# Tokens in runs of four per partition, and router gates stored without a transpose

## Chip, cores and metric

The kernel runs on one core of a Trainium2 chip. The metric is the device time of one execution in microseconds (us), median over several runs.

## The reference

Two blocks on x of shape (2, 512, 128) in float32, with two context matrices of 77 rows. First, cross-attention with 16 heads of 64: layer norm of x (twice), queries from x, keys and values from the context, softmax, output projection, added to x. Then a mixture of 8 experts with the best 2 per token:

```python
logits = x @ Wg + bg
probs = softmax(logits)
top_v, top_i = top_k(probs, 2)
top_v = top_v / (top_v.sum(-1) + 1e-6)
combine = sum_k top_v[k] * onehot(top_i[k], 8)
for e in range(8):
    h = silu(x @ W1[e] + b1[e]) * (x @ W3[e] + b3[e])
    out = out + combine[..., e:e+1] * (h @ W2[e] + b2[e])
x = x + out          # x of this block is layer-normed on the way in
```

## The kernel before

The 1024 tokens are handled as T = 8 token tiles of 128 rows, four (TB) for each half of the batch. Each engine has a program of its own, written out by hand, and they meet at semaphores. The order of the work on an engine or a DMA queue is therefore the order of the code of its block.

**Attention** (to about 75 us). SP's queue loads x in two parts, then the projection weights, the expert weights W2 (all of them) and zeros for three scratch tensors in DRAM. PE computes scores per token tile, DVE and ACT the softmax, POOL multiplies by the reciprocal row sum (L529), PE transposes and multiplies (L1418, L1436). The result is x2; its normed form is xf.

**Routing** (about 60 to 90 us). DVE finds the two best experts of each token and PE counts ranks, so that each (token, k) pair gets a slot in one of NT = 23 tiles of 128 slots; a tile belongs to one expert. xf is stored to xf_scratch in three groups of token tiles (4, 2 and 2; L442). The first FULL = 5 expert tiles are filled from the first 6 token tiles, so that experts can start early; the others follow when all are ranked (idx_ok). The row numbers of the tokens come from a table row_of (L499), made by POOL.

**Experts** (77 to 150 us). For each tile j: POOL gathers its 128 rows of xf_scratch by an indirect DMA (L572, tiles 1 to 22), PE transposes them (L1362), ACT copies (L739), PE multiplies with W1 and W3 (L1375), ACT takes silu (L750), DVE adds a bias and multiplies (L1095), PE multiplies with W2 (L1388), DVE adds b2 into y_sb (L1104), and POOL scatters the 128 rows to y_scratch (L581, tiles 0 to 20). POOL's order is gather(j + 8), scatter(j). After scatter(15) POOL gathers the gates of the last two tiles (L596) and then builds eight diagonal matrices of gates for the second half (L604). W1 and W3 of a tile are fetched by SP (expert_weights, L423 to L430) into a ring of 4; SP waits until the tile four back has used its slot (lin_mm), reads the expert's number, and issues two loads of 256 KB.

The gates: DVE computes gate_w [128 tokens, 2, 8] after tile 7 (L1107 to L1115, gate_ok). PE transposes it after tile 9 (L1499), DVE copies it to gateT after tile 10 (L1134, gateT_ok), and SP stores it, between the weights of tile 13 and tile 14 (L449 to L453), to gate_scratch in the order of the tokens.

**The end** (from 150 us). The last two tiles (DIRECT) are not scattered: DVE makes from a table of token numbers (iota_n, L543) and the gathered gates a 128x1024 matrix for each (back_to, L1045, placed in DVE's order after the tiles 18 and 19), and PE multiplies (L1402). The other results are read back: when all scatters have landed (y_st), SP reads the first half of the tokens from y_scratch (L460, two loads, one for each k) and ACT's queue the second half (L771). The first half is weighted on ACT and DVE (L776, L1141), the second by PE with the diagonals (L1510). DVE and ACT write the sums (L1145, L778), and SP (L463) and ACT's queue (L780) store them.

In all of this, token tile t and partition p hold token t * 128 + p:

```python
x_v = x.rearrange("b (t p) d -> p (b t) d", p=P)
out_rows = out.rearrange("b (t p) d -> p (b t) d", p=P)
```

Of the kernel before, what the change touches and what calls it, by code (L numbers as in the profile page):

```python
# [27 lines left out]
P = 128  # L28
BANK = 512
# [5 lines left out]
def build(nc, x, ctx_in, w_q, w_kv, w_out, gamma, beta, w_g, b_g, w_1, b_1, w_3, b_3, w_2, b_2, out):  # L35
# [18 lines left out]
    with ctx:  # L54
# [136 lines left out]
        gateT = sb("gateT", [K * T, P])  # L191
# [95 lines left out]
        gateT_mm = sem("gateT_mm")  # L287
        gateT_ok = sem("gateT_ok")
# [87 lines left out]
        out_rows = out.rearrange("b (t p) d -> p (b t) d", p=P)  # L376
        OWN_AT = [psum[:, RANK_BANK, :], psum[:, 6, :]]
        GATE_AT = psum[0:K * T, RANK_BANK, 0:P]
# [12 lines left out]
        def _(sp):  # L391
            x_v = x.rearrange("b (t p) d -> p (b t) d", p=P)
            sp.dma_start(x_sb[:, 0:TB, :], x_v[:, 0:TB, :]).then_inc(ld["x0"], 16)
            sp.dma_start(wkv_sb[:, 0:INNER], w_kv[:, 0:INNER]).then_inc(ld["wk"], 16)
            sp.dma_start(wq_sb, w_q[:, :]).then_inc(ld["wq"], 16)
            sp.dma_start(x_sb[:, TB:T, :], x_v[:, TB:T, :]).then_inc(ld["x1"], 16)
# [11 lines left out]
            for k in range(K):  # L408
                for t in groups[2]:
                    row = k * (N + P) + t * P  # L410
                    sp.dma_start(xf_dram[row:row + P, :], zero_rows[:, :]).then_inc(zero_st, 16)
# [20 lines left out]
            for n, g in enumerate(groups):  # L432
                if n == 2:
                    sp.wait_ge(eid_1_ok, 1)
                    for j in range(WR):
                        expert_weights(j)
                sp.wait_ge(xf_ok, g.stop)
                if n == 2:
                    sp.wait_ge(zero_st, 16 * K * len(g))
                for k in range(K):  # L440
                    row = k * (N + P) + g.start * P
                    sp.dma_start(xf_dram[row:row + len(g) * P, :].rearrange("(t p) d -> p t d", p=P),  # L442
                                 xf[:, g.start:g.stop, :]).then_inc(xf_st[n // 2], 16)

            for j in range(WR, NT):
                if j == FULL:
                    sp.wait_ge(eid_ok, 1)
                elif j == 2 * FULL + 4:
                    sp.wait_ge(gateT_ok, 1)  # L449
                    for k in range(K):  # L450
                        row = k * (N + P)
                        sp.dma_start(gate_dram[row:row + N, :].rearrange("(t p) o -> t (p o)", p=P),
                                     gateT[k * T:(k + 1) * T, :]).then_inc(gate_st, 16)  # L453
                expert_weights(j)
# [3 lines left out]
            for k in range(K):  # L458
                row = k * (N + P)
                sp.dma_start(y_back[:, k, 0:TB, :],  # L460
                             y_dram[row:row + BANK, :].rearrange("(t p) d -> p t d", p=P)).then_inc(back[0][k], 16)
            sp.wait_ge(o_ok, 1)
            sp.dma_start(out_rows[:, 0:TB, :], xn[:, 0:TB, :]).then_inc(stored, 16)  # L463
# [3 lines left out]
        def _(pool):  # L467
# [11 lines left out]
            def other_constants():  # L479
# [19 lines left out]
                pool.iota(row_of[:, :, :], pattern=[[P, T], [N + P, K]], base=-PAD_ROW, channel_multiplier=1,  # L499
# [23 lines left out]
            for t in range(T):  # L523
# [9 lines left out]
                if t == 0:  # L533

                    later = slice(TB, T)
                    pool.wait_ge(st_free, slot[("xnT", 2)] + 1)
                    pool.tensor_scalar(xn_hi[:, later, :], xnT[:, later, :], 1.0, 1.0, ALU.mult, ALU.mult).then_inc(xn_split, 1)
                    pool.wait_ge(xn_split, 1)
                    pool.tensor_tensor(xn_lo[:, later, :], xnT[:, later, :], xn_hi[:, later, :].bitcast(F32),
                                       ALU.subtract).then_inc(xn_ok[2], 1)  # L540
                elif t == 2:
                    pool.wait_ge(st_free, slot[("vo", len(vo_groups) - 1)] + 1)
                    pool.iota(iota_n, pattern=[[1, N]], base=0, channel_multiplier=0,  # L543
                              allow_small_or_imprecise_dtypes=True).then_inc(iota_n_ok, 1)
# [46 lines left out]
            def gather_gates():  # L591

                pool.wait_ge(gate_st, 16 * (1 + K))
# [23 lines left out]
        def _(act):  # L617
# [151 lines left out]
            for k in range(K):  # L769
                row = k * (N + P) + BANK  # L770
                act.dma_start(y_back[:, k, TB:T, :],  # L771
                              y_dram[row:row + BANK, :].rearrange("(t p) d -> p t d", p=P)).then_inc(back[1][k], 16)
# [7 lines left out]
            act.dma_start(out_rows[:, TB:T, :], xn[:, TB:T, :]).then_inc(stored, 16)  # L780

        @block.vector
        def _(dve):
# [340 lines left out]
            for j in range(2, NT + 1):  # L1124
# [3 lines left out]
                if j == 3:  # L1128
                    direct_tokens()
                elif j == FULL + 3:  # L1130
                    gates()
                elif j == FULL + 6:
                    dve.wait_ge(gateT_mm, 1)
                    dve.tensor_copy(gateT[:, :], GATE_AT).then_inc(gateT_ok, 1)  # L1134
                elif NT - AFTER <= j < NT - AFTER + DIRECT:
                    back_to_tokens(j - NT + AFTER)
# [11 lines left out]
        def _(pe):  # L1148
# [342 lines left out]
            for j in range(3, NT + 1):  # L1491
# [5 lines left out]
                if j == FULL + 5:  # L1497
                    pe.wait_ge(gate_ok, 1)
                    pe.transpose(GATE_AT, gate_w[:, :, :].rearrange("p k t -> p (k t)"), ident[:, :]).then_inc(gateT_mm, 1)  # L1499
            pe.wait_ge(gateT_ok, 1)  # L1500
# [39 lines left out]
```

## Time and profile before

| | |
|---|---|
| median of 3 runs | 162.56 us (162.53 to 163.21) |
| the profiled execution's own time | 163.61 us |
| its span in the profile | 161.9 us |
| PE busy | 146.7 us (91%), 1217 matmuls |
| DVE / ACT / POOL busy | 103.0 (64%) / 76.9 (47%) / 85.6 us (53%) |
| moved by DMA | 24.50 MB, 23821 packets, 16713 of them of 512 B to 2 KB |

The page of the profile gives one execution. Busy shares are averages over all stages; the chain that ended last is followed back from the last instruction, at each step to what released it. "issue" in it is time in which the engine waited for nothing that the profile shows; what released a step is inferred. The DMA share is that of 16 DMA engines; it can be above 1 where their packets overlap.

### The profile page before, as it was taken

To read this page: it belongs to the slowest core of one execution; us is meant where nothing else is said; L and a number is where in the kernel's file an instruction comes from. 1 tells how busy PE (TensorE), PEld (TensorE's weight loads), DVE (VectorE), ACT (ScalarE), POOL (GpSimd) and SP (SyncE) were. 2 spreads that over 40 slices of the span, in tenths; PEclk is the share of its full clock that TensorE was granted. 3 is DMA by queue.
4 is the path that set the end of the run, shared out by engine and by line. 5 is a ranking of instruction groups with operands and counts; after the bars stand their busy time and mean duration, and the time that the engine had idled before them with its cause. 6 is when DMAs were issued, how large, how long until landed. Compare 5 with 4: busy or idle time off the path is not lost.

```text
span 161.9 us, 4080 instructions
## 1 busy us (share of the span) xinstructions
PE 146.7 (91%) x1217; PEld 137.4 (85%) x1217; DVE 103.0 (64%) x318; ACT 76.9 (47%) x214; POOL 85.6 (53%) x106
## 2 busy tenths in 40 slices
PE   6988896999999999897899898999997999999980
PEld 6977785779998999886778798999997999999970
DVE  0536699989899967987769764364633635665030
ACT  3078356857464694730633336335343445352031
POOL 3640002948553685304810897777777777987000
PEclk9999999999999999999999999999999999999999
DMA  4999895030000004038770298767337998401364
GB/s 145 315 311 290 218 163 92 6 107 26 2 2 4 0 0 130 18 108 265 238 216 12 65 313 300 249 186 256 117 115 231 344 324 278 133 20 49 116 159 130
DMA packets 23821, 24.50 MB, mean 151 GB/s; under 512 B 2525, under 2 KB 16713, under 8 KB 23801
## 3 DMA queue, kind: packets, MB, share of 16 engines
q1 hardware_dynamic: 20608, 20.57, 43.0%
q0 software_dynamic: 1440, 2.82, 5.9%
q10 hardware_dynamic: 1753, 0.87, 2.0%
q8 instruction: 10, 0.16, 0.5%
q14 instruction: 10, 0.08, 0.1%
HBM read 19.91 MB, written 4.33 MB: 150 GB/s over the span
## 4 chain that ended last, share of the span: by engine, by line
PE 54%; POOL 13%; DVE 10%; ACT 9%; issue 8%; DMA 3%; ACTq 1%; POOLq 0%; DVEq 0%
PE psum L1375 15%; PE psum L1436 8%; PE psum L1388 7%; POOL y_scratch L581 6%; PE psum L1418 5%; PE psum L1185 4%; POOL early L604 3%; DMA y_back<-y_scratch 3%; POOL g_room L572 2%; PE psum L1151 2%; PE psum L1153 2%; PE psum L1152 2%; DVE prob L848 2%; DVE negmax L843 2%; ACT g_room L650 2%
## 5 line engine op out<-in xcount | busy, mean ns | idle before, releaser
L1375 PE MATMUL psum<-probT,w 128*128 128x128 f32 x368 | 45.6, 277 | 2.8 <-issue 1.4
L1375 PEld LDWEIGHTS psum<-probT,w 128*128 128x128 f32 x368 | 43.0, 192 | 4.0 <-issue 2.1
L750 ACT ACTIVATE prob<-psum,bias_col 128x128 f32<-128x128 f32 x92 | 26.3, 368 | 37.8 <-PE psum L1375 37.8
L1095 DVE SCALAR_TENSOR_TENSOR probT<-psum,bias_col,prob 128x128 f32<-128x128 f32 x92 | 26.0, 344 | 28.1 <-ACT prob L750 27.4
L572 POOL DMA_INDIRECT g_room<-xf_scratch,idx x22 | 22.2, 1010 | 19.2 <-DVE idx L1029 7.6
L529 POOL TENSOR_TENSOR prob<-prob,rowsum 128x1232 f32<-128x1232 f32 x8 | 18.0, 2252 | 23.6 <-DVE rowsum L839 23.6
L1388 PE MATMUL psum<-w,probT 128*128 x184 | 25.1, 279 | 0.2
L1388 PEld LDWEIGHTS psum<-w,probT 128*128 128x128 f32 x184 | 22.6, 191 | 0.8 <-issue 0.6
L1436 PE MATMUL psum<-vo,probT 128*128 128x128 f32 (+1 forms) x160 | 19.3, 276 | 0.0
L1436 PEld LDWEIGHTS psum<-vo,probT 128*128 128x128 f32 (+1 forms) x160 | 18.5, 192 | 0.0
L581 POOL DMA_INDIRECT y_scratch<-xnT,out_row x16 | 15.8, 986 | 4.7 <-issue 4.1
L690 ACT ACTIVATE probT<-psum 128x512 f32<-128x512 f32 (+1 forms) x24 | 10.9, 493 | 9.0 <-PE psum L1418 8.9
L843 DVE TENSOR_REDUCE negmax<-psum 128x16 f32<-128x1232 f32 x8 | 11.5, 1432 | 3.2 <-PE psum L1153 3.2
L848 DVE TENSOR_TENSOR prob<-psum,negmax 128x1232 f32<-128x1232 f32 x8 | 11.5, 1441 | 0.3
L1418 PE MATMUL psum<-ident,prob 128*128 128x128 f32 x80 | 11.3, 276 | 0.4 <-ACT vo L690 0.4
L836 DVE TENSOR_REDUCE rowsum<-prob 128x16 f32<-128x1232 f32 x8 | 11.3, 1418 | 0.3 <-ACT prob L673 0.3
L673 ACT ACTIVATE prob<-prob 128x1232 f32<-128x1232 f32 x8 | 9.8, 1228 | 2.9 <-DVE prob L848 2.9
L739 ACT ACTIVATE probT<-psum 128x128 f32<-128x128 f32 x23 | 6.7, 291 | 8.3 <-PE psum L1354 6.4
L1185 PE MATMUL psum<-ident 128*128 128x128 f32 x47 | 8.8, 356 | 1.6 <-POOL ident L470 1.6
L1151 PE MATMUL psum<-g_room,xn_hi 128*128 128x512 f32 (+1 forms) x24 | 9.1, 379 | 1.3 <-ACT xnT L626 1.3
L1418 PEld LDWEIGHTS psum<-ident,prob 128*128 128x128 f32 x80 | 8.7, 140 | 1.2 <-issue 0.6
L1185 PEld LDWEIGHTS psum<-ident 128*128 128x128 f32 x47 | 7.7, 189 | 1.6 <-POOL ident L470 1.6
(185 smaller groups left out, 209.8 us busy)
## 6 DMA issues: line engine op xcount, KB each, us to landing
w<-in_L_ffn_W_dram SPq DMA_DIRECT2D x54, 256.0 KB, 4.6
early<-in_L_xattn_W_kv_dram SPq DMA_DIRECT2D x2, 512.0 KB, 6.1
y_scratch<-zero_rows SPq DMA_DIRECT2D x2, 512.0 KB, 8.2
x_sb<-in_x_dram SPq DMA_DIRECT2D x2, 256.0 KB, 4.8
early<-in_L_xattn_W_q_dram SPq DMA_DIRECT2D x1, 512.0 KB, 5.9
early<-in_L_xattn_W_out_dram SPq DMA_DIRECT2D x1, 512.0 KB, 8.5
early<-in_L_ffn_b_dram SPq DMA_DIRECT2D x1, 512.0 KB, 5.1
xf_scratch<-xf SPq DMA_DIRECT2D x2, 256.0 KB, 2.6
```

The lines of the kernel that those rows point to most:

```text
L529: pool.tensor_tensor(prob[:, t % NP_, :].rearrange("p (h m) -> p h m", h=H), prob[:, t % NP_, :].rearrange("p (h m) -> p h m", h=H), rowsu ...
L572: pool.indirect_dma_start(xg[:, j % GR, :], None, xf_dram[:, :], bass.IndirectOffsetOnAxis(ap=idx[:, j:j + 1], axis=0)).then_inc(xg_ok[j % ...
L581: pool.indirect_dma_start(y_dram[:, :], bass.IndirectOffsetOnAxis(ap=rows_of[:, j:j + 1], axis=0), y_sb[:, j % YR, :], None).then_inc(y_st ...
L750: act.activation(silu[:, j % 2, c, :], psum[:, 2 * (j % 2), c * P:(c + 1) * P], ACT.Silu, bias=bias_col[:, 0, bass.ds(expert, 1), c]).then ...
L843: dve.tensor_reduce(negmax[:, t, :], scores(t), AX.X, ALU.max, negate=True).then_inc(s_dve, 1)
L848: dve.tensor_tensor(heads(t), scores(t), negmax[:, t, :].rearrange("p (h o) -> p h o", o=1).broadcast_to([P, H, M]), ALU.add).then_inc(s_s ...
L1095: dve.scalar_tensor_tensor(out=hT[:, j % 2, c, :], in0=psum[:, 2 * (j % 2) + 1, c * P:(c + 1) * P], scalar=bias_col[:, 1, bass.ds(expert[j ...
L1185: pe.transpose(psum[:, bank, 0:P], ident[:, :], ident[:, :])
L1375: ins = pe.matmul(psum[:, 2 * (j % 2) + a, c * P:(c + 1) * P], w13[:, j % WR, a, c * P:(c + 1) * P], xt[:, j % XR, :], start=True, stop=True)
L1388: ins = pe.matmul(Y_AT[j % 2], hT[:, j % 2, c, :], w2[:, bass.ds(expert[j], 1), c, :].rearrange("p e d -> p (e d)"), start=(c == 0), stop= ...
L1418: ins = pe.transpose(bank[0:rows(c), k * P:(k + 1) * P], prob[:, t % NP_, c * P:c * P + rows(c)], ident[:, :])
L1436: ins = pe.matmul(bank[:, 0:P], probT[0:rows(c), t % 2, c, :], vo[0:rows(c), t // TB, c, :], start=(c == 0), stop=(c == CH - 1))
```

## The change

Within each half of the batch, token tile t and partition p now hold token 4 * p + t. A partition's four rows follow each other in memory, in x, in the three scratch tensors and in the result, so loads and stores of whole halves have rows of 2 KB (of 1 KB for a group of two tiles of xf) where they had rows of 512 bytes. The two tables of token numbers, row_of and iota_n, follow. The gates of a partition are then in the order of memory too, in runs of four: gate_w is stored as it is, in four stores of 128 rows with 16 bytes each. The transpose on PE, the copy on DVE, their buffer and two semaphores go, and SP waits for gate_ok where it waited for gateT_ok.

```diff
-        out_rows = out.rearrange("b (t p) d -> p (b t) d", p=P)
+        out_rows = out.rearrange("b (p t) d -> p b t d", p=P)
+
+        def rows_of_half(dram, k, half):
+            row = k * (N + P) + half * BANK
+            return dram[row:row + BANK, :].rearrange("(p t) d -> p t d", p=P)
+
-            x_v = x.rearrange("b (t p) d -> p (b t) d", p=P)
-            sp.dma_start(x_sb[:, 0:TB, :], x_v[:, 0:TB, :]).then_inc(ld["x0"], 16)
+            x_v = x.rearrange("b (p t) d -> p b t d", p=P)
+            sp.dma_start(x_sb[:, 0:TB, :], x_v[:, 0, :, :]).then_inc(ld["x0"], 16)
...
-                    row = k * (N + P) + t * P
-                    sp.dma_start(xf_dram[row:row + P, :], zero_rows[:, :]).then_inc(zero_st, 16)
+                    sp.dma_start(rows_of_half(xf_dram, k, t // TB)[:, t % TB, :], zero_rows[:, :]).then_inc(zero_st, 16)
...
-                    row = k * (N + P) + g.start * P
-                    sp.dma_start(xf_dram[row:row + len(g) * P, :].rearrange("(t p) d -> p t d", p=P),
+                    sp.dma_start(rows_of_half(xf_dram, k, g.start // TB)[:, g.start % TB:g.start % TB + len(g), :],
                                  xf[:, g.start:g.stop, :]).then_inc(xf_st[n // 2], 16)
...
                 elif j == 2 * FULL + 4:
-                    sp.wait_ge(gateT_ok, 1)
+                    sp.wait_ge(gate_ok, 1)
                     for k in range(K):
-                        row = k * (N + P)
-                        sp.dma_start(gate_dram[row:row + N, :].rearrange("(t p) o -> t (p o)", p=P),
-                                     gateT[k * T:(k + 1) * T, :]).then_inc(gate_st, 16)
+                        for half in range(B):
+                            sp.dma_start(rows_of_half(gate_dram, k, half).rearrange("p t o -> p (t o)"),
+                                         gate_w[:, k, half * TB:(half + 1) * TB]).then_inc(gate_st, 16)
                 expert_weights(j)
...
             for k in range(K):
-                row = k * (N + P)
-                sp.dma_start(y_back[:, k, 0:TB, :],
-                             y_dram[row:row + BANK, :].rearrange("(t p) d -> p t d", p=P)).then_inc(back[0][k], 16)
+                sp.dma_start(y_back[:, k, 0:TB, :], rows_of_half(y_dram, k, 0)).then_inc(back[0][k], 16)
             sp.wait_ge(o_ok, 1)
-            sp.dma_start(out_rows[:, 0:TB, :], xn[:, 0:TB, :]).then_inc(stored, 16)
+            sp.dma_start(out_rows[:, 0, :, :], xn[:, 0:TB, :]).then_inc(stored, 16)
...
-                pool.iota(row_of[:, :, :], pattern=[[P, T], [N + P, K]], base=-PAD_ROW, channel_multiplier=1,
+                pool.iota(row_of[:, :, :].rearrange("p (b t) k -> p b t k", b=B), pattern=[[BANK, B], [1, TB], [N + P, K]],
+                          base=-PAD_ROW, channel_multiplier=TB,
...
-                    pool.iota(iota_n, pattern=[[1, N]], base=0, channel_multiplier=0,
+                    pool.iota(iota_n.rearrange("p (b t q) -> p b t q", b=B, t=TB), pattern=[[BANK, B], [1, TB], [TB, P]],
+                              base=0, channel_multiplier=0,
...
-                elif j == FULL + 6:
-                    dve.wait_ge(gateT_mm, 1)
-                    dve.tensor_copy(gateT[:, :], GATE_AT).then_inc(gateT_ok, 1)
...
-                if j == FULL + 5:
-                    pe.wait_ge(gate_ok, 1)
-                    pe.transpose(GATE_AT, gate_w[:, :, :].rearrange("p k t -> p (k t)"), ident[:, :]).then_inc(gateT_mm, 1)
-            pe.wait_ge(gateT_ok, 1)
```

ACT's reads of y_scratch and its store change in the same way as SP's, the second load of x as the first, and POOL's wait before the gather of gates counts five stores in place of three.

SP's queue around the gate store, before the change: the weights of the tiles 12 and 13, the store, the weights of tile 14 (w is the ring of W1 and W3).

```order
L427 TENSOR_LOAD eid [waits lin_mm]
L427 ISA x2
L429 ISA
L429 DMA w<-in_L_ffn_W_dram 128x512 x2
L452 DMA gate_scratch<-gateT 8x128 [waits gateT_ok]
L452 DMA gate_scratch<-gateT 8x128
L427 TENSOR_LOAD eid [waits lin_mm]
L427 ISA x2
L429 ISA
L429 DMA w<-in_L_ffn_W_dram 128x512 x2
```

The same place with the change:

```order
L427 TENSOR_LOAD eid [waits lin_mm]
L427 ISA x2
L429 ISA
L429 DMA w<-in_L_ffn_W_dram 128x512 x2
L451 DMA gate_scratch<-gate_w 128x4 [waits gate_ok]
L451 DMA gate_scratch<-gate_w 128x4 x3
L427 TENSOR_LOAD eid [waits lin_mm]
L427 ISA x2
L429 ISA
L429 DMA w<-in_L_ffn_W_dram 128x512 x2
```

The store stays at its place; it waits for another semaphore and has four DMAs for two.

PE between the W2 product of tile 9 and the W1 product of tile 11, before the change (w is W1 or W2, probT the buffer that also holds xt and hT):

```order
L1388 ISA [waits h_ok]
L1388 MATMUL psum<-w,probT 128x128
L1499 MATMUL psum<-ident,gate_w 16x128 [waits gate_ok]
L1368 TENSOR_LOAD eid
L1368 ISA x2
L1375 MATMUL psum<-probT,w 128x128 [waits silu_ok,w_ok3,xt_ok]
```

The same place with the change:

```order
L1382 ISA [waits h_ok]
L1382 MATMUL psum<-w,probT 128x128
L1362 TENSOR_LOAD eid
L1362 ISA x2
L1369 MATMUL psum<-probT,w 128x128 [waits silu_ok,w_ok3,xt_ok]
```

The transpose of the gates is gone; everything else stands in its old order. On DVE the copy L1134 is gone in the same way.

## Rows read from the trace of the kernel before

**Rows 1.** The page: busy time of the engines, and the chain's shares by engine

```profile
PE 146.7 (91%) x1217; PEld 137.4 (85%) x1217; DVE 103.0 (64%) x318; ACT 76.9 (47%) x214; POOL 85.6 (53%) x106
PE 54%; POOL 13%; DVE 10%; ACT 9%; issue 8%; DMA 3%; ACTq 1%; POOLq 0%; DVEq 0%
```

**Rows 2.** The chain in order of time: start us, us, what

```profile
122.68 0.30 DVEq L1089
...
151.54 5.00 DMA y_back<-y_scratch
```

**Rows 3.** Timeline of POOL: start us, us, engine, line, operation, idle before

```profile
95.95 1.02 POOL L572 DMA_INDIRECT g_room<-xf_scratch,idx  x1 [0.19 <-issue]
...
138.18 5.12 POOL L604 TENSOR_SCALAR early<-ident,gate_w 128x128 f32<-128x128 f32 x8
...
140.54 1.60 POOL L604 TENSOR_SCALAR early<-ident,gate_w 128x128 f32<-128x128 f32 x2
...
143.48 1.05 POOL L581 DMA_INDIRECT y_scratch<-xnT,out_row  x1 [0.17 <-issue]
...
148.67 0.97 POOL L581 DMA_INDIRECT y_scratch<-xnT,out_row  x1 [0.30 <-issue]
```

**Rows 4.** Timeline of DVE, the gates, the matrices back_to, and tile 20

```profile
109.74 0.19 DVE L1114 TENSOR_TENSOR gate_w<-expo,den 128x16 f32<-128x16 f32 x1
...
140.78 0.90 DVE L1045 TENSOR_SCALAR early<-early,token_of,slot_gate 128x1024 f32<-128x1024 f32 x1
...
143.57 0.80 DVE L1045 TENSOR_SCALAR early<-early,token_of,slot_gate 128x1024 f32<-128x1024 f32 x1
...
146.17 0.28 DVE L1104 TENSOR_TENSOR xnT<-psum,early 128x128 f32<-128x128 f32 x1
```

**Rows 5.** SP's queue: its wait (us, times, longest), then its timeline

```profile
SPq L452 <- DVE gateT L1134: 5.8, 1, 5.8
...
110.98 0.81 SPq L429 DMA_DIRECT2D w<-in_L_ffn_W_dram  x2
117.63 0.68 SPq L452 DMA_DIRECT2D gate_scratch<-gateT  x2
...
119.31 1.77 SPq L429 DMA_DIRECT2D w<-in_L_ffn_W_dram  x2
```

**Rows 6.** Timeline of PE, the W1 and W3 products of tiles 10, 11, 13, 14

```profile
111.08 1.95 PE L1375 MATMUL psum<-probT,w 128*128 128x128 f32 x16
...
113.97 1.95 PE L1375 MATMUL psum<-probT,w 128*128 128x128 f32 x16
...
119.55 1.95 PE L1375 MATMUL psum<-probT,w 128*128 128x128 f32 x16
...
123.41 2.02 PE L1375 MATMUL psum<-probT,w 128*128 128x128 f32 x16 [0.91 <-issue]
```

**Rows 7.** Stretches: length, busy times, PE clock, DMA share, GB/s (weights; read; store)

```profile
72.00:73.50 1.50, 0.88 (x15) 0.64 (x14) 1.14 (x7) 0.00 (x0) 0.00 (x0) 1.00 0.97 310
93.00:94.00 1.00, 0.92 (x8) 0.95 (x9) 0.96 (x6) 0.00 (x0) 1.00 (x1) 1.00 0.93 358
152.00:156.00 4.00, 3.99 (x35) 3.69 (x33) 0.00 (x0) 1.28 (x4) 0.00 (x0) 1.00 0.95 262
153.50:154.50 1.00, 1.00 (x11) 1.00 (x10) 0.00 (x0) 0.07 (x1) 0.00 (x0) 1.00 1.15 342
...
159.50:161.00 1.50, 0.00 (x0) 0.00 (x0) 0.00 (x0) 0.00 (x0) 0.00 (x0) 1.00 0.99 285
```

**Rows 8.** Timeline of PE, the products of the two direct tiles

```profile
151.18 3.74 PE L1402 MATMUL psum<-xnT,early 128*128 128x128 f32 x32
```

**Rows 9.** Timeline of the start, the statistics of x and the first key products

```profile
4.21 0.87 DVE L798 BATCH_NORM_STATS2 stats<-x_sb 128x6 f32<-128x128 f32 x4 [4.21 <-DMA x_sb<-in_x_dram]
...
7.45 2.44 PE L1219 MATMUL psum<-ctxT,early 128*128 128x154 f32 x16
```

**Rows 10.** Timeline of POOL, the normalization of token tile 3, after the number table

```profile
41.16 2.25 POOL L529 TENSOR_TENSOR prob<-prob,rowsum 128x1232 f32<-128x1232 f32 x1 [1.35 <-DVE rowsum L839]
```

**Rows 11.** DMA issues: queue, times, median us from issue to landing

```profile
slot_gate<-gate_scratch,idx POOLq DMA_INDIRECT x2, 3.1
```

More of the change, by code:

```diff
@@ L190, in build @@
         gate_w = sb("gate_w", [P, K, T])
-        gateT = sb("gateT", [K * T, P])
         base_e = sb("base_e", [P, (T - FIRST) * E])
@@ L286, in build @@
         gate_ok = sem("gate_ok")
-        gateT_mm = sem("gateT_mm")
-        gateT_ok = sem("gateT_ok")
         gate_st = sem("gate_st")
@@ L374, in y_bank @@
             return psum[:, Y_OWN[t], 0:P] if t in Y_OWN else stage_bank(("y", t))[:, 0:P]
-        out_rows = out.rearrange("b (t p) d -> p (b t) d", p=P)
+        out_rows = out.rearrange("b (p t) d -> p b t d", p=P)
+        def rows_of_half(dram, k, half):
+            row = k * (N + P) + half * BANK
+            return dram[row:row + BANK, :].rearrange("(p t) d -> p t d", p=P)
         OWN_AT = [psum[:, RANK_BANK, :], psum[:, 6, :]]
-        GATE_AT = psum[0:K * T, RANK_BANK, 0:P]
         AFTER = 4
@@ L391, in _ @@
         def _(sp):
-            x_v = x.rearrange("b (t p) d -> p (b t) d", p=P)
-            sp.dma_start(x_sb[:, 0:TB, :], x_v[:, 0:TB, :]).then_inc(ld["x0"], 16)
+            x_v = x.rearrange("b (p t) d -> p b t d", p=P)
+            sp.dma_start(x_sb[:, 0:TB, :], x_v[:, 0, :, :]).then_inc(ld["x0"], 16)
             sp.dma_start(wkv_sb[:, 0:INNER], w_kv[:, 0:INNER]).then_inc(ld["wk"], 16)
             sp.dma_start(wq_sb, w_q[:, :]).then_inc(ld["wq"], 16)
-            sp.dma_start(x_sb[:, TB:T, :], x_v[:, TB:T, :]).then_inc(ld["x1"], 16)
+            sp.dma_start(x_sb[:, TB:T, :], x_v[:, 1, :, :]).then_inc(ld["x1"], 16)
             sp.dma_start(wkv_sb[:, INNER:2 * INNER], w_kv[:, INNER:2 * INNER]).then_inc(ld["wv"], 16)
@@ L591, in gather_gates @@
             def gather_gates():
-                pool.wait_ge(gate_st, 16 * (1 + K))
+                pool.wait_ge(gate_st, 16 * (1 + K * B))
                 for n in range(DIRECT):
@@ L769, in _ @@
             for k in range(K):
-                row = k * (N + P) + BANK
-                act.dma_start(y_back[:, k, TB:T, :],
-                              y_dram[row:row + BANK, :].rearrange("(t p) d -> p t d", p=P)).then_inc(back[1][k], 16)
+                act.dma_start(y_back[:, k, TB:T, :], rows_of_half(y_dram, k, 1)).then_inc(back[1][k], 16)
             act.wait_ge(gate_ok, 1)
@@ L779, in _ @@
             act.wait_ge(o_ok_2, 1)
-            act.dma_start(out_rows[:, TB:T, :], xn[:, TB:T, :]).then_inc(stored, 16)
+            act.dma_start(out_rows[:, 1, :, :], xn[:, TB:T, :]).then_inc(stored, 16)
         @block.vector
```

## Prediction

> **What bounds the kernel now.** I read the page first, then the chain of waits in order of time, then the timeline of the engines that the chain names, and last the rates of the DMA engines in the stretches that the change touches.
>
> The page gives PE 91% busy and 54% of the chain, and POOL only 53% busy [rows 1]. That is an average over stages. In order of time the chain passes from DVE to POOL at 123.0 us and stays there until the last scatters; then come the read of y_scratch (151.54, 5.00 us) [rows 2], eight matmuls, one ACT copy and the store. So the last 39 us have another bound than the middle.
>
> Is the step at 123 real? POOL's timeline says that it had been saturated since 95.95 us: gathers and scatters follow each other with 0.30 us between them (0.19 and 0.30 in the first and last row of these) [rows 3]. The last scatter starts at 148.67, while its tile was ready at 146.17 + 0.28 = 146.45 [rows 4]. POOL is 2.2 us late. **The moment at which y_scratch is complete is set by POOL alone**; PE only has to be ready before the read lands. It is: its last product over the two direct tiles runs from 151.18 for 3.74 us, to 154.92 [rows 8], and the read that it needs next lands at 156.54 (151.54 + 5.00) [rows 2].
>
> **The change, part by part.**
>
> *Gates without a transpose: PE and SP.* PE loses one transpose; it delays the next tile by 0.10 us (2.89 from 111.08 to 113.97, where the two tiles to 119.55 take 2.79 each) [rows 6]. The larger thing is on SP. Its queue sits 5.8 us in the wait for gateT, between the weights of expert tile 13 (issued at 110.98) and those of tile 14 (119.31 for 119.8) [rows 5]. The weights of tile 14 land so late that PE stands idle 0.91 us and starts at 123.41 in place of 119.55 + 2.79 = 122.34 [rows 6]: 1.07 us late. In the changed order SP waits for gate_ok instead: DVE finished the gates at 109.93 (109.74 + 0.19) [rows 4], before SP arrives at 111.79 (110.98 + 0.81). Four stores at 0.34 us each, as the two now, take 1.4 us (issue could cost more for 128 rows than for 8; at twice as much it is 2.8), and reading the expert number about 1.0 us (118.31 to 119.31) [rows 5]. So the weights of tile 14 are issued at 114.2 to 115.6 and land within 4.1 us (119.31 to 123.41), by 118.3 to 119.7, over 2.5 us before 122.34. PE and all that follows it run some **1.2 us earlier** (1.07 + 0.10). What is this worth at the end? Nothing by itself, since POOL sets the last scatter and PE had 1.6 us in hand there. The DVE copy of gateT (0.27 us) is covered too.
>
> *What the earlier PE collides with.* POOL builds eight gate diagonals from 138.18 to 143.30. Seven take 0.59 us, one takes 0.43 us more: the pair from 140.54 lasts 1.60 [rows 3], and in it DVE runs the 128x1024 comparison, at 140.78 for 0.90 us [rows 4]. The second such comparison, at 143.57, just misses the diagonals and meets a scatter, which takes 1.05 in place of 0.98: 0.07 us lost. Both move 1.2 us forward, to about 139.6 and 142.4, and now both lie inside the diagonals. POOL loses 0.43 more and regains 0.07: **+0.36 us**, all of it on the path, since five scatters stand behind. From both sides: 0 if the second falls between two diagonals, +0.8 (its whole duration) if POOL is held throughout.
>
> *y_scratch read back: 512-byte rows become 2 KB rows.* The four reads (1.05 MB) run from 152 to 156 at 262 GB/s on average, 342 at best [rows 7]. The changed read has the exact form of a weight load (128 partitions, 2 KB each, 256 KB in one piece), and those run at 310 GB/s in the first 1.5 us after a silent stretch and at 358 later [rows 7]. With these rates: 465 KB in 1.5 us, the other 584 KB in 1.63 us, 3.13 us in place of 4.0: **-0.9 us**. Bounds: 0 (342 GB/s in the middle is near the weights' 358, so the slow edges may be latency that stays), and -1.3 for the weights' rate per busy engine, 358 / 0.93 = 385 GB/s, from the first packet on (2.7 us). I take the value between, since it has the start-up of a like transfer in it. PE does not take the gain back: its first eight matmuls on y_back can end by about 155.9, and the last read lands at about 156.54 - 0.9 + 0.36 = 156.0.
>
> *Result stored in 2 KB rows.* 524 KB, at 285 GB/s on the plateau [rows 7]. No row shows a 2 KB write to memory. One end: no gain. The other: the weights' 358 GB/s, 1.46 in place of 1.84 us. The engines are fully busy in the store (share 0.99) and yet move less than the weights do at 0.93, so the time goes into the rows and not into waiting; I take **-0.4 us**.
>
> *Input loads.* x moves in a quarter of the packets, and may land some tenths earlier. DVE normalizes it from 4.21 on, but PE comes out of its warm-up only for the first key product at 7.45 [rows 9] and wants the normalized x after it. Gain 0; if that cover were gone, some 0.3 us would show.
>
> *xf stores, zeros, numbering.* The stores of xf are earlier than the gathers' other condition (POOL waits for the index, not for them), the zero stores keep their 512-byte rows. The same 23 slots are filled, with other tokens in them; every gather and scatter keeps 128 rows of 512 bytes. The table of 1024 numbers gets three dimensions; POOL idles 1.35 us behind it, before its next normalization [rows 10]. 0, as long as the table takes under 1.35 us more.
>
> **Sum.** +0.36 - 0.9 - 0.4 = -0.94 us. The profiled execution took 163.61 us (span 161.9 and 1.7 around it), so it would take 162.67; the median of the runs lies 1.05 below the profiled one, at 162.56. Predicted: **161.6 us**. About 0.5% (0.8 us) is what a measurement of this kernel can tell from no change; the forecast is just beyond it.
>
> **Rivals.**
>
> *1. The read and the store are not bound by row size.* For: 342 GB/s in the middle of the read; its edges may be start-up. Against: the store's plateau of 285 at full share. Then only +0.36 remains, or up to 0.5 less: 162.4 to 162.9, no change. The Trainium skill's page "DMA: Bandwidth & Descriptors", section Specifications, holds that 512 bytes already suffice for line rate; by that the longer rows bring nothing and the time is that of this rival. The plateau of 285 beside the weights' 358 speaks against it, the 342 for it. Chance 0.25.
>
> *2. The second comparison does not hit POOL.* DVE's order moves less, or the comparison still waits for the gathered gates (the second gather lands at about 140.2, 3.1 us [rows 11] after 137.1). Then -1.3: 161.3 us. Chance 0.14.
>
> *3. POOL is not the bound; PE's 1.2 us come through.* For: the chain names a DVE step just ahead of 123.0. Against: POOL's unbroken cadence. Then about -0.94 - 1.2: 160.4 us. Chance 0.04.
>
> *4. Slower: the gate stores hold up the rings.* The change writes 2048 gates as 512 rows of 16 bytes in place of 16 rows of 512, on SP's queue ahead of the weights of tile 14. If each of the four occupied the DMA engines for some 3 us one after the other (what a gather of 128 single gates takes to land, 3.1 us [rows 11]), they would end at about 124, the weights would land at 128 and PE would be 6 us late, 5 us more than now. PE's room at the end would take some 2 of that, less the gains: about 164.5 us. It decides once the four hold the rings beyond about 119, 1.8 us each. Against: the 128 rows of 4 bytes in the same gather are small work beside its fixed latency, and four DMAs overlap. The same page and section says that under 512 bytes a DMA reads, changes and writes back; no run here shows such a cost by itself, and in the direction of that rule lies this rival. Chance 0.05.
>
> **How the numbers follow.** Forecast 0.52, rivals 0.25, 0.14, 0.04, 0.05. The forecast's own range is 161.1 to 162.2 (its bounds on read, store and collision, not all at once). With rival 1 above and rival 2 below, the range is 160.9 to 162.9 us. Faster by over 0.5% means under 161.75: 0.33 of the forecast's 0.52, rivals 2 and 3: 0.51. Slower by over 0.5%: rival 4 and a little: 0.06. Within: 0.43.
>
> **What would show it.** In the changed profile: no wait of SP at the gate store, no idle PE at tile 14, PE's last direct product ending near 153.7; the weights' cadence unbroken. POOL unchanged in time up to 138.2, then diagonals of about 5.55 us, last scatter at about 149.0. The read of y_scratch in about 3.1 us of traffic, the store with a plateau over 330 GB/s. I am wrong if the diagonals stay at 5.1 us (rival 2), if the read's landing stays at 5.0 us after its issue (rival 1), if the last scatter moves forward by a microsecond (rival 3), or if PE waits longer at tile 14 than before (rival 4).

## Result, and the profile after

The changed kernel takes 161.94 us (median, 161.1 to 162.85), beside 162.72 us for the kernel before in the same session: ratio 0.9952, 95% interval 0.9933 to 0.9972, or -0.8 us. Predicted were 161.6 us (-0.94) in a range of 160.9 to 162.9.

The profiled execution has a span of 159.4 us and its own time is 161.19 us. The page answers to [rows 1] with a PE that lost one matmul and 1.6 us of busy time (most of this comes from a slow start of the first trace, see below: in the kernel before, profiled again, PE is busy for 145.4 us):

```profile
PE 145.1 (91%) x1216; PEld 135.6 (85%) x1216; DVE 102.9 (65%) x317; ACT 76.7 (48%) x214; POOL 85.9 (54%) x106
```

SP's queue at the gate store, beside [rows 5] (start us, us, what):

```profile
110.82 1.84 SPq L451 DMA_DIRECT2D gate_scratch<-gate_w  x4
113.57 5.50 SPq L429 DMA_DIRECT2D w<-in_L_ffn_W_dram  x6
```

The wait of 5.8 us is gone, the four stores take 1.84 us, and the weights of tile 14 leave at 113.57 instead of 119.31. PE, beside [rows 6], keeps its cadence of 2.79 us through tile 14 (start us, us, what):

```profile
118.35 1.95 PE L1369 MATMUL psum<-probT,w 128*128 128x128 f32 x16
121.14 1.95 PE L1369 MATMUL psum<-probT,w 128*128 128x128 f32 x16
123.92 1.95 PE L1369 MATMUL psum<-probT,w 128*128 128x128 f32 x16
```

Timeline of POOL, beside [rows 3]:

```profile
136.69 5.56 POOL L603 TENSOR_SCALAR early<-ident,gate_w 128x128 f32<-128x128 f32 x8
142.42 1.04 POOL L580 DMA_INDIRECT y_scratch<-xnT,out_row  x1 [0.17 <-issue]
...
147.60 0.97 POOL L580 DMA_INDIRECT y_scratch<-xnT,out_row  x1 [0.30 <-issue]
```

Timeline of DVE, the two comparisons, beside [rows 4]:

```profile
138.48 1.12 DVE L1042 TENSOR_SCALAR early<-early,token_of,slot_gate 128x1024 f32<-128x1024 f32 x1
...
141.22 0.88 DVE L1042 TENSOR_SCALAR early<-early,token_of,slot_gate 128x1024 f32<-128x1024 f32 x1
```

Both comparisons (138.48 to 139.60 and 141.22 to 142.10) now lie inside the diagonals (136.69 to 142.25), and these take 5.56 us for 5.12. The end of the chain, beside [rows 2]:

```profile
150.38 4.44 DMA y_back<-y_scratch
154.87 1.17 PE psum L1500 x8
156.06 0.60 ACT xn L775
```

Two stretches with the rates of read and store (last columns: granted clock, DMA share, GB/s), beside [rows 7]:

```profile
152.50:153.50 1.00, 0.07 (x1) 0.00 (x0) 0.00 (x0) 0.22 (x1) 0.00 (x0) 1.00 1.04 399
...
157.50:158.50 1.00, 0.00 (x0) 0.00 (x0) 0.00 (x0) 0.00 (x0) 0.00 (x0) 1.00 1.02 385
```

The plateau of the read is at 399 GB/s where it was at 342, that of the store at 385 where it was at 285, at a share of busy DMA engines that is lower in the read (1.04 beside 1.15) and about the same in the store (1.02 beside 0.99). The bytes and the queues are the same in both kernels; e3, e10 and e4 below change nothing but the size of these rows and show the same rates.

**A shift that the change did not make.** The new trace is 1.1 us early long before any changed operation matters: POOL's first normalization starts at 26.14, and in the trace of before at 27.22. The kernel before, profiled again (e1), starts it at 26.20. The difference arises in the first 8 us. Sixteen warm-up transposes of PE, in the timeline of the kernel before, first trace:

```profile
4.03 3.62 PE L1185 MATMUL psum<-ident 128*128 128x128 f32 x16
```

The same in e1:

```profile
4.06 2.61 PE L1185 MATMUL psum<-ident 128*128 128x128 f32 x16
```

And in the changed kernel:

```profile
4.40 2.26 PE L1179 MATMUL psum<-ident 128*128 128x128 f32 x16
```

3.62 us for 16 is 0.23 us for each; the eleven matmuls that the changed kernel's trace has in 5.00 to 6.00 take some 0.1 us each. PE leaves its slow pace at about 8 us in the one trace and at 5 to 5.5 us in the others, the start of everything behind it moves with it, and the column of the granted clock reads 1.00 in all three. So one profile against one profile overstates the gain, and from here on stages are compared by their lengths and not by their times from the start.

**Lengths of the last stages** (us), worked out from the timelines of each trace: from the start of the diagonals to the start of the last scatter; from SP's issue of the read to the last landing (the start of the chain's step "DMA y_back" and its length, less SP's issue); from there to ACT's issue of its store; from that issue to the end of the span. SP issues its store a little earlier than ACT; the last column is from SP's issue to the end.

| trace | diagonals to last scatter | read | landing to ACT's store | ACT's store to end | SP's store to end |
|---|---|---|---|---|---|
| before, first | 10.49 | 5.51 | 1.86 | 3.50 | 3.64 |
| before, again (e1) | 10.52 | 5.52 | 1.86 | 3.36 | 3.60 |
| change | 10.91 | 4.86 | 1.87 | 2.71 | 3.07 |
| change, again (e2) | 10.93 | 4.96 | 2.68 | 2.39 | 3.61 |

The first two columns are the prediction's collision (+0.42) and its read (-0.65). The third is equal except in e2, of which below (1.87 in e4, e5, e6 and e9 too). The store is the fourth column, -0.65 to -0.8. The last column says -0.5 to -0.6 for the same store; the difference is that SP's half leaves 0.36 us ahead of ACT's in the change and 0.14 or 0.24 us ahead in the traces of before. In e2 it leaves 1.2 us ahead, so there neither column can be set beside the others. Between last scatter and SP's issue of the read lie 2.36 us in all four. Together, from the diagonals to the end, the kernel before takes 23.72 and 23.62 us, the change 22.71 and, in e2, 23.32.

### The profile page after: what moved, and what is told of

The parts are those of the page before. It is cut to its first block, busy times and chain, and to the rows that moved or that the text cites. A ratio compares the mean times of both kernels' runs of the same rounds, so it can differ in the third digit from the quotient of the medians.

```text
span 159.4 us, 4078 instructions
## 1 busy us (share of the span) xinstructions
PE 145.1 (91%) x1216; PEld 135.6 (85%) x1216; DVE 102.9 (65%) x317; ACT 76.7 (48%) x214; POOL 85.9 (54%) x106
## 4 chain that ended last, share of the span: by engine, by line
PE 49%; DVE 13%; POOL 10%; ACT 9%; DMA 8%; issue 7%; ACTq 1%; POOLq 1%; DVEq 0%
PE psum L1369 13%; PE psum L1430 8%; PE psum L1382 6%; PE psum L1412 5%; POOL early L603 3%; DMA g_room<-xf_scratch,idx 3%; DMA y_back<-y_scratch 3%; PE psum L1145 2%; PE psum L1147 2%; PE psum L1146 2%; DMA ctx_sb<-in_ctx_dram 2%; POOL y_scratch L580 2%; POOL expo L556 2%; DVE prob L845 2%; POOL g_room L571 2%
## 5 line engine op out<-in xcount | busy, mean ns | idle before, releaser
L1145 PE MATMUL psum<-g_room,xn_hi 128*128 128x512 f32 (+1 forms) x24 | 9.1, 378 | 1.3 <-ACT xnT L625 1.3
L1179 PE MATMUL psum<-ident 128*128 128x128 f32 x47 | 7.5, 316 | 1.6 <-POOL ident L467 1.6
L1147 PE MATMUL psum<-g_room,xn_hi 128*128 128x512 f32 (+1 forms) x24 | 8.5, 355 | 0.0
```

The source lines that it names most:

```text
L1145: pe.matmul(dst, w_h, m_h, start=True, stop=False)
L1147: return pe.matmul(dst, w_h, m_l, start=False, stop=True)
```

## Experiments

All times are ratios to the kernel before, run between them on the same chip; e1 to e4 form one session (163.02 us for the kernel before), e5 to e7 a second (162.87), e8 to e10 a third, on another chip (162.90). Between kernels of different sessions the ratios are compared, not the times.

**e1 and e2: both kernels once more,** under the conditions of the others.

> The kernel before, once more, for its trace. Theory S (start): the executions of one kernel differ by up to 1.4 us because PE's matmuls run at the slow pace (0.21 us a transpose) for a time that differs from run to run; then this trace has another moment of the change of pace than 7.9 us, and the time of POOL's first normalization (27.22 before) moves with it by the same amount, while everything from there to the end keeps its length within 0.2 us. Rival: the start is the same in all executions of this kernel (27.2) and the 1.08 us by which the changed kernel's trace is earlier there belongs to the change. Time against before: 1.000.

> The changed kernel, once more. Theory S: the first normalization on POOL does not lie at 26.14 again but anywhere between 25.9 and 27.3, as in the kernel before; from there on the parts repeat: diagonals 5.5 us (5.12 before), read of y_scratch landing 4.8 us after ACT's first issue (5.5 before), store issue to end of span 2.7 us (3.5 before). Rival: the early start repeats, within 0.1 us. Ratio to before 0.993 to 0.997.

Measured: e1 0.9981 (0.9958 to 1.0004), e2 0.9956 (0.9930 to 0.9982). A label of its own for the same kernel moves the ratio by 0.2%, within its interval; e2 repeats the result. e2's trace brought the first thing that nobody had forecast. The timeline of PE in it:

```profile
148.53 3.74 PE L1396 MATMUL psum<-xnT,early 128*128 128x128 f32 x32
154.07 3.17 PE L1500 MATMUL psum<-y_back,early 128*128 128x128 f32 x16 [1.80 <-DMA y_back<-y_scratch]
```

The stretches behind (the granted clock is the third column from the right):

```profile
154.00:155.00 1.00, 0.93 (x8) 0.96 (x8) 0.20 (x1) 0.95 (x4) 0.00 (x0) 1.00 0.47 178
155.00:156.00 1.00, 0.92 (x6) 0.73 (x6) 0.97 (x5) 0.00 (x0) 0.00 (x0) 0.72 0.00 0
156.00:157.00 1.00, 1.00 (x6) 0.94 (x5) 0.66 (x1) 0.00 (x0) 0.00 (x0) 0.50 0.00 0
```

PE had finished its direct products 1.80 us before the read landed; soon after it resumed, the granted clock fell to 0.50 (1.2 GHz). The sixteen last products take 3.17 us; in the first trace of the change, after 1.09 us of idle time and with the clock at 1.00, they take 2.37. That is the 0.8 us in the third column of the table.

**e3: the 2 KB rows of the read alone.**

```diff
-                             y_dram[row:row + BANK, :].rearrange("(t p) d -> p t d", p=P)).then_inc(back[0][k], 16)
+                             y_dram[row:row + BANK, :].rearrange("(p t) d -> p t d", p=P)).then_inc(back[0][k], 16)
```

and the same in ACT's reads.

> The kernel before with only the four reads of y_scratch in 2 KB rows; the rows of the two halves come back in another order than they were scattered, so the result holds other tokens' sums. Theory: the read's part (issue to last landing) shrinks from 5.5 to 4.85 us, diagonals 5.1, last scatter unchanged relative to the first gather after the index; time -0.6 us (0.996). Rival (rows do not matter): 5.4 us or more, time 1.000.

Measured: 0.9981 (0.9956 to 1.0006), no more than e1. But its profile is not that of a read without value. The last read lands some 5.0 us after SP's issue (5.52 in e1), and in the middle it runs at 399 GB/s, with nothing changed but its rows:

```profile
153.00:154.00 1.00, 1.00 (x11) 1.00 (x11) 0.00 (x0) 0.01 (x1) 0.00 (x0) 1.00 1.04 399
```

What it also shows is an execution in which PE fell behind. Its timeline of PE at tile 14, where the stall of [rows 6] is left in this kernel:

```profile
123.10 2.78 PE L1375 MATMUL psum<-probT,w 128*128 128x128 f32 x16 [1.84 <-issue]
```

The stretches behind it, granted clock third from the right:

```profile
124.00:125.00 1.00, 1.00 (x8) 1.00 (x7) 0.00 (x0) 0.64 (x3) 0.69 (x2) 0.59 0.99 266
125.00:126.00 1.00, 1.00 (x7) 1.00 (x6) 0.00 (x0) 0.51 (x2) 0.70 (x2) 0.50 1.03 391
126.00:127.00 1.00, 1.00 (x7) 1.00 (x7) 0.96 (x4) 0.28 (x1) 0.69 (x2) 0.50 1.07 414
127.00:128.00 1.00, 1.00 (x8) 1.00 (x8) 0.27 (x2) 0.00 (x0) 0.91 (x1) 0.71 0.75 236
```

The weights of tile 14 came 1.84 us late here (0.91 in the first trace, 1.16 in e1), the clock fell to 0.50 for two us, and PE ran some 2 us behind. Its direct products end at 156.24 (152.50 + 3.74), after the read, so PE and not the read released the end in this execution. So this run shows that the read is shorter, and decides nothing about what that is worth at the end; it was repeated without the stall as e10. It does say what the stall can cost, and the change takes that away.

**e4: the 2 KB rows of the store alone.**

```diff
-            sp.dma_start(out_rows[:, 0:TB, :], xn[:, 0:TB, :]).then_inc(stored, 16)
+            sp.dma_start(out.rearrange("b (p t) d -> p b t d", p=P)[:, 0, :, :], xn[:, 0:TB, :]).then_inc(stored, 16)
```

and the same for ACT's.

> The kernel before with only the two stores of the result in 2 KB rows, in which the result's rows stand in another order. Theory: from ACT's store issue to the end of the span 2.7 us in place of 3.5, time -0.7 us (0.996). Rival: the two differ by the plateau alone (385 against 285 GB/s), 0.5 us less; or nothing, if the end of the span hangs on the latency of a write to memory.

Measured: 0.9949 (0.9926 to 0.9972), which is 0.3% or 0.5 us below e1 of the same session, just at the edge of what the two intervals can tell apart. From SP's store to the end of the span: 3.17 us (e1: 3.60); from ACT's: 2.73 (e1: 3.36). A stretch of 1 us in the middle of the read, which has its old rows here, and one in the middle of the store:

```profile
152.50:153.50 1.00, 1.00 (x12) 1.00 (x11) 0.00 (x0) 0.16 (x1) 0.00 (x0) 1.00 1.16 341
158.00:159.00 1.00, 0.00 (x0) 0.00 (x0) 0.00 (x0) 0.00 (x0) 0.00 (x0) 0.62 1.02 385
```

The read is where it was, the store has the 385 GB/s of the change. By itself the new store brings as much as the whole change does in that session (e2), within intervals of 0.25% on both sides. That fits a collision that takes back most of what the read brings (+0.42 and -0.65 in the table).

**e5: the stall of SP alone,** removed in the kernel before by storing the gates two tiles later, when they have long been ready.

```diff
-                elif j == 2 * FULL + 4:
+                elif j == 2 * FULL + 6:
```

> The kernel before, transpose and all, with the gate store two tiles further back in SP's queue (before the weights of tile 16). It takes away SP's stall and nothing else. Theory (POOL bounds the end, and an earlier PE only makes DVE's second comparison fall on the diagonals): PE is not idle at tile 14, its last direct product ends 1.1 us earlier, the diagonals take 5.55 in place of 5.12 us, the last scatter starts 0.35 us later, time +0.3 us (1.002). Rival (PE's 1.1 us count): time -0.7 us or more (0.996).

Measured: 1.0031 (1.0006 to 1.0056), slower by little more than its interval. PE's cadence is unbroken (118.75, 121.54, 124.33), the diagonals take 5.58 us, the way to the last scatter 10.94 us: exactly the collision. PE's microsecond by itself brings nothing.

Whether the collision alone makes this kernel slower is not shown. In the profiled execution (162.53 us) the way from the diagonals to the end of the span is 23.81 us, only 0.1 to 0.2 more than before: with PE out of the way earlier, the two stores leave further apart (0.54 us), and ACT's takes 3.10 us to the end. And seven of the twelve executions have a granted clock of 0.981 to 0.989, as a mean over the whole execution, where one of the seventeen of the kernel before in that session has; their median is 163.27 us. The three at 0.992 and 0.993 have a median of 162.44, the two at 0.997 and 0.998 took 163.14 and 163.37. In the traces of e2, e3 and e10, with means of 0.985 to 0.989, the clock fell while PE still had products to do. So a PE that is done earlier, waits longer and then runs at the lower clock is a rival to the collision for the 0.3%, and no run separates them.

**e6: the collision alone,** removed from the changed kernel by placing the two comparisons two tiles later in DVE's order.

```diff
-        AFTER = 4
+        AFTER = 2
```

> The changed kernel with the two 128x1024 comparisons on DVE two tiles later (after the tiles 20 and 21), past the diagonals. Theory: diagonals 4.7 us in place of 5.56, the last scatter starts 0.8 us earlier after the first gather behind the index, and the time is 0.7 us under the change's. Rival (each POOL instruction is slow for another reason, or POOL is not the bound): diagonals stay at 5.5, or they shrink and the end does not move.

Measured: 0.9917 (0.9893 to 0.9941), 161.39 us, 0.35 to 0.4% or about 0.6 us less than the change (0.9952; 0.9956 in e2). The way from the diagonals to the last scatter is 10.12 us, and the diagonals take the bare time, as POOL's timeline shows:

```profile
136.71 4.68 POOL L603 TENSOR_SCALAR early<-ident,gate_w 128x128 f32<-128x128 f32 x8
```

0.88 us less for the two comparisons (5.56 to 4.68), 0.44 for each, 0.79 of it left at the last scatter, since the comparisons now lie beside scatters (two of them take 1.05 and 1.11 us for 0.98 and 0.97); and 0.42 from the diagonals to the end of the span (22.29 us beside 22.71).

**e7 and e8: is it POOL's order that sets the end?** The diagonals are wanted only when y_scratch has been read back; in both kernels they stand ahead of the last five scatters. e7 is the changed kernel, e8 the kernel before, each with them behind:

```diff
                 if j == NT - AHEAD:
                     gather_gates()
-                    gate_diagonals()
+            gate_diagonals()
```

> The changed kernel with POOL's eight diagonals after the last scatter in place of before the last five. Theory (POOL's own order sets when y_scratch is complete): the scatters then wait for DVE's tiles, the last one starts at tile 20's result, 2 us earlier than in the change, the diagonals are built while the read is under way, and the time falls by 1.5 to 2.2 us against the change (ratio to before about 0.984). Rival (something else releases the read, such as the landing of DMAs already queued): under 0.5 us.

> The kernel before, with POOL's eight gate diagonals made after the last scatter instead of after scatter(15), as e7 had it in the changed kernel. Theory: in e7 the end belonged to PE (its direct products ran without a gap into the last sixteen products at 152.85), so what the change is worth on top of this order is PE's 1.1 us (SP stall and transpose gone) plus the faster store (0.75), while the read has time in hand: about 1.85 us above e7's 159.56, so 161.4 us, ratio to the kernel before about 0.991. Rival A: the change is worth here what it was worth in the old order, 0.8 us: 160.4 us. Rival B: read, store and PE add up, 0.65 + 0.75 + 1.1 = 2.5 us: 162.1 us. The profile should show idle PE at tile 14 of about 1 us, diagonals of 4.68 us after the last scatter, SP's read issued near 148, and PE without a gap before its last products.

Measured: e7 0.9795 (0.9774 to 0.9817), 159.56 us; e8 0.9929 (0.9895 to 0.9964), 161.75 us. e7 is the best kernel of this study, 1.6% or about 2.5 us under the change. In its timeline POOL waits for DVE again before its last scatters and PE goes from its direct products into the last ones without a gap; the bound of the end has passed from POOL to PE. POOL:

```profile
142.03 1.29 POOL L580 DMA_INDIRECT y_scratch<-xnT,out_row  x1 [0.95 <-DVE xnT L1101]
144.82 0.96 POOL L580 DMA_INDIRECT y_scratch<-xnT,out_row  x1 [1.50 <-DVE xnT L1101]
145.83 4.68 POOL L603 TENSOR_SCALAR early<-ident,gate_w 128x128 f32<-128x128 f32 x8
```

And PE:

```profile
149.28 3.74 PE L1396 MATMUL psum<-xnT,early 128*128 128x128 f32 x32
152.85 1.95 PE L1500 MATMUL psum<-y_back,early 128*128 128x128 f32 x16
```

In this order the change is worth 1.34% or 2.2 us (0.65 more or less by the two intervals), close to three times as much as in the old one. PE's earlier time now counts: the last products start at 152.85 in e7 and at 154.20 in e8, 1.35 us apart, and 1.57 by lengths (POOL's first normalization starts at 26.35 in e7 and at 26.13 in e8). Of this, 1.42 us are PE's idle time at tile 14 in e8 (0.91 in the first trace) and 0.1 the transpose. From ACT's store to the end it is 2.44 us in e7 and 2.68 in e8. Together that is 1.8 us, the theory's sum (1.85), though with more of it on PE and less on the store than the theory had. Rival A of e8 (0.8 us again) has fallen; between the theory and rival B (2.5) the interval of the times does not decide.

**e9: does idle time of PE at the end cost the median?** The changed kernel with nine transposes more between the direct products and the last ones.

```diff
             for n in range(DIRECT):
                 own_rows(n)
+            warm_up(9, 0)
             pe.wait_ge(diag_ok, 1)
```

> The changed kernel, with nine extra transposes on PE (about 1.0 us at the fast pace, into a PSUM bank that is free by then) between its direct products and the wait for the read of y_scratch. Theory: in some executions the change leaves PE idle so long before its last products (1.80 us in e2) that its granted clock falls (0.72, then 0.50) and the last products take 3.17 us in place of 2.37; with the extra work the idle time is under 1 us, the clock stays at 1.00 to the end, the slow executions vanish: median 0.2 to 0.5 us under the change's (e2: 162.13), ratio about 0.993 to 0.9945, and a profile with last products of about 2.4 us. Rival A: the fall of the clock is rare or its loss lies beside the DVE half of the output: no difference, 0.9956 again. Rival B: the extra transposes still run when the read lands and push the last products back: 0 to 0.3 us slower than the change.

Measured: 0.9954 (0.9930 to 0.9978), the same as e2. The timeline of PE has what the edit wanted, an idle time of 0.73 us and last products of 2.37 us; the granted clock stays at 1.00 until they are done:

```profile
152.32 1.15 PE L1179 MATMUL psum<-ident 128*128 128x128 f32 x9
154.19 2.37 PE L1501 MATMUL psum<-y_back,early 128*128 128x128 f32 x16 [0.73 <-DMA y_back<-y_scratch]
```

Yet the median is 161.93 us, and the slowest of its twelve executions (162.9) is as slow as e2's. Rival A holds. The single executions say more: of the twenty of the change, five have a mean granted clock of 0.983 to 0.987 (e2's trace has 0.985), and their median is 161.80 us; the seven that took 162.3 us or more all have 1.000. Of e9's twelve none is under 0.995. So the edit takes the fall away, and the fall is not what makes an execution of the change slow. What sets the spread of some 1.5 us was not tried by an experiment; the start of the traces (above) shows one source of 1.1 us.

**e10: the read alone, without the stall:** e3's edit on top of e5's.

> The kernel of e5 (gate store moved behind the weights of tile 15, so that no SP stall is left) with the four reads of y_scratch in rows of 2 KB as in e3; the stored rows and the rest stay as they were, so that the tokens that are added up are not each other's. In e3 the idle PE at tile 14 was followed by a granted clock of 0.5 to 0.7 and the gain of the read was not to be seen; here nothing makes PE wait there. Theory: the read lands 0.65 us earlier after its issue (4.4 to 4.6 us in place of 5.0 to 5.1), all of it on the path: e5's 163.22 less 0.65, 162.6 us, ratio about 0.9985. Rival A: the read is worth nothing at the end (PE or DVE bound there): 163.2 us, 1.003. Rival B: the read is worth the 0.9 us of the prediction: 162.3 us, 0.9965.

Measured: 0.9983 (0.9959 to 1.0007), against e5's 1.0031 in another session: 0.48% or 0.8 us less, with half-widths of 0.25% on both sides. The read takes 5.01 us from SP's issue to its last landing (150.89 to 151.32 + 4.58), where e5 takes 5.55. Its timeline of PE again has a long idle time before the last products, with a clock of 0.50 soon behind it:

```profile
154.74 3.02 PE L1510 MATMUL psum<-y_back,early 128*128 128x128 f32 x16 [1.51 <-DMA y_back<-y_scratch]
```

The read is worth something at the end (rival A's 163.2 us has fallen), and 0.65 and 0.9 us cannot be told apart by the times. The traces can: 0.54 here, 0.65 in the first trace of the change.

## Why the prediction was right

**PE's 1.2 us, worth nothing at the end: right.** SP's wait for the gates and PE's idle time at tile 14 are gone as forecast, and the issue of the four stores (1.84 us) lies between the two values given (1.4 and 2.8). e5 shows the removal by itself, and it gains nothing. Rival 3, by which PE's time would have come through, has fallen with it. e8 against e7 shows the other side: with POOL's order mended, the same time counts.

**The collision, +0.36 us: right.** The diagonals take 5.56 us where 5.55 were forecast, and the way to the last scatter is 0.42 us longer. The 0.07 us that the prediction took back from the first scatter do not come back: it takes 1.04 us in the change too, with the comparison over at 142.10 (1.05 before), so its length was not the comparison's doing. Rival 2 has fallen (in e2 the first comparison did wait, 0.33 us, for the gathered gates, and still lay inside the diagonals). e5 makes the collision in the kernel before, e6 takes it out of the changed one. At the end of the span the profiled executions show less of it than at the last scatter (e6: 0.42 of 0.79). The lower bound (nothing, if the comparison fell between two diagonals) came true in neither; each comparison cost 0.44 us, about half of its own duration.

**The read, -0.9 us: right in kind, a third too large.** It is -0.65 (-0.56 in e2, -0.54 between e5 and e10). The rate was not the error: in the middle the read runs at 399 GB/s, above the 358 that I took and above the 385 of the bound. What stayed are the edges. Of the 4.86 us from issue to last landing, the 1.05 MB at 399 GB/s would fill 2.6, which leaves 2.2. In the kernel before the rest is about as long: 1.05 MB at 342 GB/s fill 3.1 of 5.51 us, which leaves 2.4. I had put only the first 1.5 us at a lower rate and counted the rest at full rate to the last byte.

**The store, -0.4 us: right in kind, too small.** On the chain, from ACT's issue to the end, it is -0.65 to -0.8 us; -0.5 to -0.6 from SP's issue, and 0.3% or 0.5 us between the times of e4 and e1. Some 0.2 of it is that SP's half leaves further ahead of ACT's, which the prediction did not have. It had been the term with the least support, since no row showed a 2 KB write; the argument that a busy share of 0.99 at 285 GB/s leaves the time in the rows was the one that carried it.

**Rival 1, rows that do not matter, has fallen.** The Trainium skill's page "DMA: Bandwidth & Descriptors", section Specifications, has 512 bytes as enough for line rate. In this kernel the same bytes in rows of 2 KB run at 399 for 342 GB/s (read) and 385 for 285 (store), in e3, e10 and e4 with nothing else changed. By the rule the change would have been worth +0.4 us; it was worth -0.8.

**Rival 4, slower by the gate stores, has fallen.** The weights of tile 14 are in time. Whether 512 rows of 16 bytes cost the DMA engines something was not tried by itself; nothing behind them is late.

**The sum.** +0.42 - 0.65 - 0.7 = -0.93 us in the traces (22.71 us from the diagonals to the end, beside 23.62 and 23.72), -0.94 predicted, and -0.8 (-1.1 to -0.5) measured by the medians. That the traces meet the forecast so closely is luck: a read that was 0.25 us too large and a store that was 0.3 us too small cancel.

**The terms put at nothing: borne out.** POOL's first normalization starts at 26.14 and 26.12 us in the two traces of the change and at 26.20 in e1, so the loads of x moved it by less than 0.1 us. The table of 1024 numbers takes 1.05 us for 0.99, and POOL still idles 1.34 us behind it.

**What the prediction did not have.** A PE that is done earlier waits longer for the read, and a longer wait can cost clock (e2, e10). By e9 this is not worth a measurable part of the median here; in e5 it may be. Nor did it see that two profiles of one kernel can lie 1.1 us apart by their first 8 us; a last scatter "at about 149.0" was a wrong way to put the forecast, since it came at 147.60, and 1.1 of these 1.4 us have their reason outside the change; the remaining 0.35 lie before the diagonals and are not explained. The length from the diagonals on would have been the right one.

## What to carry to other kernels

A stall removed from an engine that does not set the end is not neutral: everything behind it moves, and here two comparisons on DVE moved onto POOL's work on the critical path. With the stall alone removed (e5) the kernel was no faster, rather 0.3% slower; how much of that is the collision and how much the lower clock after PE's longer wait is open. Before costing such an edit, ask which engine sets the end and in which order that engine works: moving work that is needed last behind work that is waited for brought 2.5 us with one line on top of the change (1.2 us in the kernel before, e8), and made the change itself worth 2.2 us instead of 0.8. And when a transfer is made denser, apply the better rate only to the part of it that runs at a plateau; latency at both ends stays.

## What the runs showed of the hardware

- Rows of 512 bytes and of 2 KB are not equal at the same busy share of the DMA engines: 342 and 399 GB/s read from DRAM, 285 and 385 GB/s written (single windows of 1 and 1.5 us; reads at shares of 1.15 and 1.04, writes at 0.99 and 1.02). With the rows alone changed: 399 GB/s (e3) and 402 (e10, 153.25 to 154.25) read, 385 (e4) written.
- A 128x1024 comparison on DVE (0.80 us alone) takes 0.44 us from the eight 128x128 multiplications on POOL that run beside it (e6 beside the change), and itself takes between 0.80 and 1.35 us there (1.35 and 0.80 in e2): the two share something, and neither is held throughout. Scatters issued by POOL beside such a comparison take up to 1.36 us (e7) for 0.97. What it is was not tried.
- Soon after idle times of PE of 1.84 us (e3), 1.80 (e2) and 1.51 (e10) in a stretch of otherwise full work, once PE worked again, the granted clock went from 1.00 (2.4 GHz) to 0.50 (1.2 GHz), in e3 for some two us, in the others until PE was done. After 1.42 (e8, at tile 14), 1.28 (e5, at the end) and 1.09 us (the change) the products that followed ran at the usual pace.
- The pace of PE in the first microseconds differs from execution to execution (about 0.23 us for a transpose until 5 to 5.5 us in some, until 8 in another) while the granted clock reads 1.00.
- A store of 128 rows of 16 bytes is issued in 0.46 us (1.84 for four), one of 8 rows of 512 bytes in 0.34 [rows 5].
